# Gated attention and channel mixing in one block, shifted inputs from PSUM, and a split output projection

## What was changed

Gated attention and mixing become two sets of engine programs in one block (`front`), over the same SBUF space. The last attention batch makes mixing's first z, transposes it and forms its shifted inputs; the last batch's closing norms run between mixing's steps. In mixing the mixed inputs are formed as mu * z + (1 - mu) * z_prev: ScalarE writes the second term from the PSUM bank, one column later, and VectorE adds the first, reading the bank too. The normalisation of z moves from VectorE to ScalarE and is done two batches ahead, with a third set of norm tiles; in TensorE's program the transposes come ahead of the r projection. The hedgehog loads are issued in the first block. In hedgehog the transposed y goes to another bank (bank 6, which the scores of each tile also use), y and w_out are each split into a high and a low part, and the projection is the sum of three products.

```diff
+        pool.memset(s.hedgehog_loads.maps[:, :, :], 0.0).then_inc(s.hedgehog_loads.cleared, 1)
+        with pool.Fori(1, B - 1) as b:
+            body(b)
+        body(B - 1, last=True)
+        s.mix.open_pool(pool)
+        root(3 * B - 1)
+        s.mix.square(pool, 0)
+        scale_ln2(B - 1)
+        root(3 * B)
+        s.mix.gpsimd(pool)
...
+            if last:
+                nc.scalar.preload_act_table(ACT.Sigmoid)
+            for e in range(EC):
+                act.wait_ge(o_ready, EC * b + e + 1)
+                nc.scalar.activation(oT.high[:, e, :], oT.full[:, e, :], ACT.Copy).then_inc(o_high, 1)
+            if not last:
+                move_xn(b + 1)
+            else:
+                s.mix.open_scalar(act)
...
+            if not last:
+                front_stats(b + 1)
+            else:
+                s.norm2.ahead_stats(nc, s, steps)
+            for e in range(EC):
+                if e == 0 and not last:
+                    front_norm(b + 1, 3 * b + 2)
+                elif e == 0:
+                    s.mix.ahead_norm(dve)
+                dve.wait_ge(o_done, EC * b + e + 1)
+                dve.wait_ge(g_ready, EC * b + e + 1)
+                nc.vector.tensor_tensor(oT.full[:, e, :], b_out[e][:, :], gT[:, e, :], ALU.mult).then_inc(o_ready, 1)
+                if e > 0:
+                    low_o(b, e - 1)
+            low_o(b, EC - 1)
+            if not last:
+                low_xn(b + 1)
+            else:
+                s.mix.open_vector(dve, steps)
+            for i in range(TT // 2):
+                dve.wait_ge(y_done, TT // 2 * b + i + 1)
+                nc.vector.tensor_tensor(y[:, 2 * i:2 * i + 2, :], bank[5 + i][:, :].rearrange("p (t c) -> p t c", t=2),
+                                        bo_row[:, :].rearrange("p (a c) -> p a c", a=1).to_broadcast([P, 2, D]),
+                                        ALU.add).then_inc(y_moved, 1)
...
+        rest_stats(B - 1)
+        rest_norm(3 * B - 1)
+        s.mix.vector(dve, steps, lambda: rest_affine(B - 1), lambda: rest_add(B - 1, 3 * B))
...
+            if not final:
+                trans_z(b + 1)
+            else:
+                s.mix.open_tensor(pe)
...
+        s.mix.tensor(pe, lambda: pe.wait_ge(y_moved, TT // 2 * B))
...
+    past = sb("past", [P, 2, KC, T])
...
+    def root_z(pool, b):
+        pool.wait_ge(var_ready, b)
+        pool.wait_ge(z_ready, TT * b)
+        nz.root_shift(pool, rstd_ready, b, shift_ready)
+    def root_y(pool, b):
+        pool.wait_ge(yvar_ready, b + 1)
+        ny.root_shift(pool, yrstd_ready, b + 1, yshift_ready)
+    def square(pool, b):
+        for m in range(KC):
+            pool.wait_ge(k_ready, KC * b + m + 1)
+            pool.tensor_tensor(kaT[:, m, :], kT[:, m, :], kT[:, m, :], ALU.mult).then_inc(ka_ready, 1)
+    def gpsimd(pool):
+        root_z(pool, 2)
+        def body(b, last=False):
+            pool.wait_ge(k_ready, KC * b + 1)
+            pool.tensor_tensor(kaT[:, 0, :], kT[:, 0, :], kT[:, 0, :], ALU.mult).then_inc(ka_ready, 1)
+            root_y(pool, b - 1)
+            pool.wait_ge(k_ready, KC * b + 2)
+            pool.tensor_tensor(kaT[:, 1, :], kT[:, 1, :], kT[:, 1, :], ALU.mult).then_inc(ka_ready, 1)
+            if not last:
+                root_z(pool, b + 2)
+        with pool.Fori(1, B - 2) as b:
+            body(b)
+        body(B - 2, last=True)
+        body(B - 1, last=True)
+        s.norm.ahead_root(pool, s, 2)
+        root_y(pool, B - 1)
+    p.open_pool, p.square, p.gpsimd = lambda pool: root_z(pool, 1), square, gpsimd
+    def move_past(act, b):
+        for k in range(KC):
+            act.wait_ge(zT_done, KC * b + k + 1)
+            for j in range(2):
+                nc.scalar.activation(past[:, j, k, 1:T], bank[k][:, 0:T - 1], ACT.Identity,
+                                     scale=rest_mu[:, 1 - j, k:k + 1]).then_inc(past_ready, 1)
+    def norm_z(act, b):
+        act.wait_ge(shift_ready, b)
+        act.wait_ge(zT_done, KC * b)
+        for t in range(TT):
+            nz.scaled(nc, z[:, t * D:(t + 1) * D], tile_of(x, b, t), t).then_inc(z_ready, 1)
+    def norm_y(act, b, first=False):
+        act.wait_ge(yshift_ready, b + 1)
+        if not first:
+            act.wait_ge(sum_ready, b)
+        for t in range(TT):
+            ny.scaled(nc, zn[:, t, :], y[:, t, :], t).then_inc(zn_ready, 1)
+    def open_scalar(act):
+        act.wait_ge(mu_ready, 1)
+        move_past(act, 0)
+    def scalar(act):
+        norm_z(act, 1)
+        def body(b, first=False, second=False, last=False, end=False):
+            for m in range(KC):
+                act.wait_ge(k_done, KC * b + m + 1)
+                nc.scalar.activation(kT[:, m, :], bank[2 + m][:, :], ACT.Relu).then_inc(k_ready, 1)
+            if not end:
+                act.wait_ge(xr_ready, KC * b + KC)
+                move_past(act, b + 1)
+            if not first:
+                norm_y(act, b - 1, second)
+            for i in range(HALVES):
+                act.wait_ge(r_done, HALVES * b + i + 1)
+                if not first:
+                    act.wait_ge(y_ready, HALVES * b)
+                nc.scalar.activation(r[:, 2 * i:2 * i + 2, :], bank[4 + i][:, :].rearrange("p (t c) -> p t c", t=2),
+                                     ACT.Sigmoid).then_inc(r_ready, 1)
+            if not (last or end):
+                norm_z(act, b + 2)
+        body(0, first=True)
+        body(1, second=True)
+        with act.Fori(2, B - 2) as b:
+            body(b)
+        body(B - 2, last=True)
+        body(B - 1, end=True)
+        norm_y(act, B - 1)
+    p.open_scalar, p.scalar = open_scalar, scalar
+    def stats_z(steps, b, first=False):
+        if not first:
+            steps.eng.wait_ge(shift_ready, b - 1)
+        nz.stats(nc, steps, [tile_of(x, b, t) for t in range(TT)], var_ready, minus=True)
+    def shift(dve, j, b):
+        dst, ready = ((xkT, xk_ready), (xrT, xr_ready))[j]
+        for k in range(KC):
+            dve.wait_ge(past_ready, 2 * KC * b + 2 * k + 2)
+            nc.vector.scalar_tensor_tensor(out=dst[:, k, :], in0=bank[k][:, :], scalar=mu[:, 1 - j, k:k + 1],
+                                           in1=past[:, j, k, :], op0=ALU.mult, op1=ALU.add).then_inc(ready, 1)
+    def gate(dve, b, first=False):
+        for i in range(HALVES):
+            dve.wait_ge(kv_done, HALVES * b + i + 1)
+            dve.wait_ge(r_ready, HALVES * b + i + 1)
+            if i == 0 and not first:
+                dve.wait_ge(zn_ready, TT * b)
+            nc.vector.tensor_tensor(y[:, 2 * i:2 * i + 2, :], bank[6 + i][:, :].rearrange("p (t c) -> p t c", t=2),
+                                    r[:, 2 * i:2 * i + 2, :], ALU.mult).then_inc(y_ready, 1)
+    def stats_y(dve, steps, b):
+        dve.wait_ge(y_ready, HALVES * b + HALVES)
+        ny.stats(nc, steps, [y[:, t, :] for t in range(TT)], yvar_ready, minus=True)
+    def rest(dve, b):
+        dve.wait_ge(zn_ready, TT * b + TT)
+        nc.vector.tensor_tensor(batch_of(x, b), batch_of(x, b),
+                                zn[:, :, :].rearrange("p t c -> p (t c)"), ALU.add).then_inc(sum_ready, 1)
+    def ahead_norm(dve):
+        dve.wait_ge(s.ahead_rstd, s.aheads)
+        for t in range(TT):
+            nz.apply(nc, z[:, t * D:(t + 1) * D], tile_of(x, 0, t), t).then_inc(z_ready, 1)
+        dve.wait_ge(w_in, W_IN)
+        nc.vector.tensor_scalar(rest_mu[:, :, :], mu[:, :, :], -1.0, 1.0, ALU.mult, ALU.add).then_inc(mu_ready, 1)
+    def open_vector(dve, steps):
+        nc.vector.memset(past[:, :, :, 0:1], 0.0).then_inc(edge, 1)
+        dve.wait_ge(edge, 1)
+        for j in range(2):
+            shift(dve, j, 0)
+        stats_z(steps, 1, first=True)
+    def vector(dve, steps, affine, add):
+        shift(dve, 0, 1)
+        stats_z(steps, 2)
+        affine()
+        dve.wait_ge(r_done, HALVES)
+        shift(dve, 1, 1)
+        gate(dve, 0, first=True)
+        add()
+        stats_y(dve, steps, 0)
+        def body(b, last=False, end=False):
+            if not end:
+                shift(dve, 0, b + 1)
+            if not (last or end):
+                stats_z(steps, b + 2)
+            if not end:
+                dve.wait_ge(r_done, HALVES * b + HALVES)
+                shift(dve, 1, b + 1)
+            rest(dve, b - 1)
+            gate(dve, b)
+            stats_y(dve, steps, b)
+        steps.loop(1, B - 2, body, 2 * Norm.STATS_STEPS)
+        body(B - 2, last=True)
+        s.norm.ahead_stats(nc, s, steps)
+        body(B - 1, end=True)
+        rest(dve, B - 1)
+    p.ahead_norm, p.open_vector, p.vector = ahead_norm, open_vector, vector
+    def trans_z(pe, b):
+        pe.wait_ge(z_ready, TT * b + TT)
+        for k in range(KC):
+            for t in range(TT):
+                last = nc.tensor.transpose(bank[k][:, t * P:(t + 1) * P],
+                                           z[:, t * D + k * P:t * D + (k + 1) * P], ident[:, :])
+            last.then_inc(zT_done, 1)
```

(205 more changed lines are left out.)

841 lines of the change are left out of this document (330 added, 511 removed).

## What the kernel has to compute

```python
x = x + _layernorm(_L0_attn_ref(_layernorm(x, axis=-1), ...))   # gated attention, x is (8, 512, 256)
x = x + _layernorm(_L0_ffn_ref(_layernorm(x, axis=-1), ...))    # channel mixing
x = x + _layernorm(_L1_attn_ref(_layernorm(x, axis=-1), ...))   # causal linear attention ("hh")
x = x + _layernorm(_L1_ffn_ref(_layernorm(x, axis=-1), ...))    # routed experts

def _L0_ffn_ref(x, W_r, W_k, W_v, mu_r, mu_k):
    x_prev = jnp.concatenate([jnp.zeros((B, 1, C), x.dtype), x[:, :-1, :]], axis=1)
    xr = mu_r * x + (1.0 - mu_r) * x_prev
    xk = mu_k * x + (1.0 - mu_k) * x_prev
    r = jax.nn.sigmoid(jnp.einsum('btc,dc->btd', xr, W_r))
    k = jnp.einsum('btc,dc->btd', xk, W_k)
    k_act = jnp.square(jax.nn.relu(k))
    return r * jnp.einsum('btc,dc->btd', k_act, W_v)

# the end of _L1_attn_ref, 16 heads of 16
y = jnp.transpose(numer / denom, (0, 2, 1, 3)).reshape(b, t, dim)
return y @ w_out.T
```

## The kernel as it stood

| | us |
|---|---|
| median of 3 runs | 1274.29 |
| lowest, highest | 1272.7, 1274.62 |
| the profiled execution | 1273.8 |
| its span | 1272.0 |
| TensorE matmul busy (share of the span) | 1001.6 (79%) |
| VectorE busy | 863.9 (68%) |
| ScalarE busy | 495.8 (39%) |
| GpSimd busy | 477.9 (38%) |

### One profiled run, no edit

The page is one execution under the profiler, slowest core; times in us unless marked ns, Lnnn a source line. Parts: engine busy times, 40 slices in busy tenths (PEclk is TensorE's granted clock), DMA queues, the critical chain, the costliest instruction groups (busy, mean ns, idle before and its releaser), DMA issues. The chain is left out here.

```text
span 1272.0 us, 23472 instructions
## 1 busy us (share of the span) xinstructions
PE 1001.6 (79%) x8739; PEld 805.0 (63%) x8739; DVE 863.9 (68%) x2131; ACT 495.8 (39%) x893; POOL 477.9 (38%) x389
## 2 busy tenths in 40 slices
PE   5999999993877659898889988480189999999920
PEld 4666666662655547776677766480078888888820
DVE  5788888877788757786688765647656655665317
ACT  4333333330233235555555554230044444444314
POOL 1221122221222235455455542300227666665343
PEclk9999999996998979999999999555589999999965
DMA  7000000001000000000000000540115455543256
GB/s 253 1 1 0 0 0 0 0 1 41 1 0 0 0 1 2 3 2 1 0 0 0 0 1 2 187 140 1 60 59 112 110 110 106 104 105 61 31 100 197
DMA packets 51726, 56.97 MB, mean 45 GB/s; under 512 B 11348, under 2 KB 43605, under 8 KB 51669
## 3 DMA queue, kind: packets, MB, share of 16 engines
q1 hardware_dynamic: 37794, 37.97, 9.2%
q0 software_dynamic: 12288, 17.05, 8.2%
q10 hardware_dynamic: 1586, 1.19, 0.3%
HBM read 35.09 MB, written 21.10 MB: 44 GB/s over the span
## 5 line engine op out<-in xcount | busy, mean ns | idle before, releaser
L140 POOL TENSOR_TENSOR ln_rstd<-ln_var,ln_mhalf 128x4 f32<-128x4 f32 x72 | 78.2, 1086 | 375.7 <-DVE ln_var L134 375.7
L1525 POOL DMA_INDIRECT acc_dram<-moe_o,moe_mine x64 | 107.4, 1679 | 113.1 <-ACT moe_o L1571 96.1
L1777 DVE TENSOR_TENSOR moe_h<-bank,moe_gate 128x512 f32<-128x512 f32 x64 | 44.2, 691 | 100.7 <-PE bank L87 100.7
L946 POOL TENSOR_TENSOR hh_feat<-hh_ex,hh_rtot 128x1024 f32<-128x1024 f32 x32 | 62.0, 1936 | 122.1 <-DVE hh_rtot L1135 122.1
L1516 POOL DMA_INDIRECT moe_got<-z_dram,moe_mine x64 | 70.9, 1107 | 96.6 <-DVE moe_mine L1742 77.4
L85 PE MATMUL bank<-moe_rh,moe_wl 128*128 128x512 f32 x256 | 102.6, 401 | 1.5 <-issue 1.5
L86 PE MATMUL bank<-moe_rl,moe_wh 128*128 128x512 f32 x256 | 100.9, 394 | 0.0
L87 PE MATMUL bank<-moe_rh,moe_wh 128*128 128x512 f32 x256 | 100.8, 394 | 0.0
L85 PE MATMUL bank<-moe_wh,moe_hl 128*128 128x256 f32 x256 | 73.0, 285 | 0.0
L86 PE MATMUL bank<-moe_wl,moe_hh 128*128 128x256 f32 x256 | 72.5, 283 | 0.0
L87 PE MATMUL bank<-moe_wh,moe_hh 128*128 128x256 f32 x256 | 72.5, 283 | 0.0
(11 more groups left out here) (275 smaller groups left out, 2982.7 us busy)
## 6 DMA issues: line engine op xcount, KB each, us to landing
moe_raw<-in_w SPq DMA_DIRECT2D x24, 512.0 KB, 5.0
x<-in_x SPq DMA_DIRECT2D x8, 512.0 KB, 11.6
z_dram<-moe_o SPq DMA_DIRECT2D x8, 512.0 KB, 4.4
acc_dram<-moe_zeros SPq DMA_DIRECT2D x8, 512.0 KB, 5.0
cl_y<-acc_dram SPq DMA_DIRECT2D x8, 512.0 KB, 4.7
out<-cl_y SPq DMA_DIRECT2D x8, 512.0 KB, 3.2
moe_got<-z_dram,moe_mine POOLq DMA_INDIRECT x64, 2.8
acc_dram<-moe_o,moe_mine POOLq DMA_INDIRECT x64, 3.8
```

The lines of the kernel that those rows point to most:

```text
L140: pool.tensor_tensor(self.rstd[:, :], self.var[:, :], self.mhalf[:, :], ALU.pow).then_inc(rstd_ready, 1)
L946: pool.tensor_tensor(feat[:, par, :].rearrange("p (h e) -> p h e", e=HD), ex[:, :, :, :].rearrange("p h s e -> p (h s) e"), rtot[:, :, :]. ...
L1525: pool.indirect_dma_start(s.acc_dram, rows_of(e, j), o[:, j, :], None, compute_op=ALU.add)\
L1777: nc.vector.tensor_tensor(h[:, q % 2, :], bank[4 + q % 2][:, :], gate[:, q % 2, :], ALU.mult)\
```

## Forecast, written ahead of the run

It took TensorE to bound mixing at about 12.4 us a batch and VectorE's chain to take over in hedgehog. Seam 18, mixing 27 and hedgehog 10 sum to 55 us: 1274.3 - 55 = 1219 us, range 1198 to 1240.

## Measured

Run time went down by 4.0%.

| | us |
|---|---|
| before, median of 4 runs (lowest to highest) | 1273.97 (1272.7 to 1274.62) |
| after, median of 4 runs (lowest to highest) | 1222.55 (1220.73 to 1224.28) |
| ratio, 95% interval | 0.9603, 0.959 to 0.9617 |
| span of the profiled execution, before and after | 1272.0, 1221.0 |

A forecast was written before the change was run, and what follows sets the result against it.

The forecast's parts named there:

- The seam: Between gated attention and mixing: TensorE goes straight on, gaining 18 of 24 us; attention's tail still holds up the second batch.
- The mixing loop: Eight mixing batches: TensorE becomes the limit at about 12.4 us instead of 15.75 each, gaining 27 us.
- Hedgehog: Last attention layer: shorter output projection, no waits for yT or o; some 10 of 35 us gained.
- The way to the other side: Hedgehog's scores wait 1 us longer in each of 32 tiles, mixing gains nothing lasting: 1285 us; chance of slower 0.03.

## Looking back

### Why the prediction was right in its total, and wrong in two of its terms

The prediction was 1219 us (1198 to 1240); measured were 1222.55, with a ratio of 0.9603 (0.959 to 0.9617) to the kernel before. The main cause of the 51 us is the front, attention and mixing in one block: with it alone, hedgehog left as it was, the kernel took 1220.23 us. Of its 52.4 us the seam between the two is 17.8, since with the overlap of attention's tail and mixing's start undone the kernel took 1240.35 us. The other 34.6 are mixing, some 30 of them in its loop over the batches.

**The seam, predicted 18 us.** The step was that TensorE's gap of 24 us closes and that attention's closing norms, now beside mixing, hold up the second batch. It held: mixing starts 22.9 us earlier, the second batch takes 17.43 us instead of 11.22, and the run with the overlap undone is 17.8 us slower.

**The mixing loop, predicted 27 us.** Measured were 34.6, its two ends included. The mechanism was right and the size was off: "TensorE becomes the limit at about 12.4 us". TensorE does become the limit, but at 11.22 us a batch, so a batch gains 4.8 us (16.0 before) and not 3.3. With the seam undone the eight batches' first projections lie 82.2 us apart from first to last, against 112.2 before; with it they lie 3.6 us further apart, for the second batch's stall. The 12.6 us of TensorE's work per batch that the figure came from were read off a stretch with a granted clock of 0.92, in which TensorE stood waiting; without gaps it reads 1.00 from 317 to 389 us, and the same matmuls take less (those of the kv projection 379 ns on average against 428). What set the old period of 16.0 us the prediction didn't say: it named z made two batches ahead in half a sentence and reckoned with loads. In the kernel before, TensorE waited for z in six batches, at the end of a chain through VectorE (statistics), GpSimd (root) and VectorE again (z); us in total, times, longest:

```profile
PE bank L793 <- DVE z L169: 22.0, 6, 4.3
```

With the lighter division of work kept but z made one batch ahead instead of two, the period is about 20 us and the kernel takes 1278.9 us, slower than before; with two batches ahead but the old division of work it is 14.2 to 14.7 us in the middle of the loop and the kernel takes 1246.49 us, VectorE busy 13.38 of 14.15 us. So in the new order of TensorE's program both are needed: looking ahead takes the chain away, the lighter VectorE then brings the period from 14 us to TensorE's 11.2. How far the chain alone would do in the old order, with the r projection ahead of the transposes, wasn't run.

**Hedgehog, predicted 10 us.** This step failed. It said that of 35 us some 10 would remain "because VectorE's chain takes over". Nothing remained: with hedgehog left as before the kernel is no slower (1220.23 against 1222.55 us, the intervals of their ratios overlap). Some 8 of the 35 us were never there: the sum set the new projection's distances from start to start, 0.7 us, against the old one's time from first start to last end, 1.03. From first start to last end the new one takes 0.95 us (starts at 521.97 and 522.64, the last lasting 0.28), so a tile gains 0.08 us and not 0.33. The removed waits did go, 17.1 us for yT (the transposed y) and 7.6 for o (the projected output). But the new subtraction of 0.36 us, for the low part of yT, moved a copy of four elements a partition, once a batch, past the start of a GpSimd multiply of 1.93 us, and the copy then took 1.84 us instead of 0.105. With the copy put ahead of the subtraction the kernel took 1203.94 us; with the copy left in place but written as a reduction it took 0.144 us and the kernel 1204.72. So the collision costs 18 us. Seven copies late by 1.74 us are 12.2 us. For the other 6 us or so the clock is the likely cause, which reads 0.96 over hedgehog with the collision and 0.99 without it; no run parts the two. And without the collision the hedgehog part is worth 16 us (1220.23 - 1203.94), more than the 10 predicted, even though TensorE still waits some 13 us for the low part.

The two wrong terms had opposite signs, about 8 us more gained than forecast and 10 to 12 us less. That the total came out only 3.5 us off is luck. The way to the other side that was named for hedgehog, scores that wait 1 us longer for the low part in each of 32 tiles, isn't what took the gain: TensorE waits for it in 13 tiles, up to 1.5 us, and the kernel is fast with it.

### What to carry to other kernels

Where no engine is full and the period is long, follow one batch's chain through the engines: here, without its head made a batch earlier, and in the new order of TensorE's program, the work taken off VectorE brought nothing (1278.9 us), and with it the lighter VectorE brought 24 us (1246.49 to 1222.55). A busy time per batch of TensorE that is read from a stretch with a lower granted clock is too long for a loop without waits (12.6 us read, 11.22 reached). Don't set distances from start to start against a time from first start to last end. Count the records of a line in both traces before comparing waits or busy times around it. When an instruction is put into VectorE's queue, look at which SBUF-to-SBUF copy or operation with two SBUF inputs behind it slides beside a GpSimd instruction, and put such a copy ahead or write it in a form that doesn't collide.

### What the runs showed of the hardware

A VectorE copy of 128x4 between SBUF tiles takes 0.105 us when it starts ahead of a GpSimd multiply of 1.93 us, and 1.84 us when it starts 0.11 us after it; a VectorE reduction of the same four elements at the same place takes 0.144 us. VectorE's scaled addition over 128x512 with both inputs in SBUF takes 1.42 us for two and 2.23 us when they start beside a GpSimd square of 1.03 us; with one input in PSUM it took 1.40 to 1.41, and 0.75 for one that ran beside such a square. That is as the section "Who interferes with whom" of the Trainium skill's "SBUF — State Buffer" has it for two SBUF inputs against a GpSimd operation that reads SBUF. TensorE's granted clock was lower where it stood waiting: 0.85 over mixing with waits of up to 9.2 us for z, 1.00 in the stretch without a wait.
